# The last pair of tiles in its own instruction order, with its last FFN tile finished in two halves

**Profiler page.** One profiled execution on the slowest core, in us unless ns is written; L12 is line 12 of the kernel. 1 busy time (PEld: TensorE's weight loads), 2 busy tenths in 40 slices (PEclk: granted clock), 3 DMA queues, 4 the chain that ended last, 5 costly groups with the idle time before them and its releaser, 6 DMA issues.

```text
span 1041.6 us, 23026 instructions; the slowest of 8 cores (1033.9 to 1041.6 us)
## 1 busy us (share of the span) xinstructions
PE 967.3 (93%) x8660; PEld 656.6 (63%) x8660; DVE 720.8 (69%) x883; ACT 418.1 (40%) x614; POOL 235.9 (23%) x279
## 2 busy tenths in 40 slices
PE   2797759999999999999999999999999999999887
PEld 1575346675767576767666675757576766667563
DVE  5767877767585758676767667585758676777462
ACT  2554624343352535252434344353435252434331
POOL 0021131403132322213130403132322313130211
PEclk9899879999999999999999999999999999999998
DMA  9642310101101020202020101101020202010001
GB/s 268 201 111 68 93 54 2 61 22 42 42 24 61 3 80 2 82 2 81 3 81 2 61 23 41 42 23 61 2 82 2 82 2 82 2 42 3 21 21 41
DMA packets 14845, 52.47 MB, mean 50 GB/s; under 512 B 1553, under 2 KB 1809, under 8 KB 14737
## 3 DMA queue, kind: packets, MB, share of 16 engines
q1 hardware_dynamic: 14738, 51.00, 15.1%
HBM read 34.22 MB, written 16.78 MB: 49 GB/s over the span
## 4 chain that ended last, share of the span: by engine, by line
PE 84%; DVE 5%; ACT 4%; issue 3%; DMA 3%; SPq 1%; POOL 0%; DVEq 0%; ACTq 0%; POOLq 0%
PE ps_A L394 40%; PE ps_A L422 11%; PE ps_A L425 10%; PE ps_T L374 8%; PE ps_T L441 3%; PE ps_B L471 3%; PE ps_S L454 3%; PE ps_B L482 3%; DMA wqA<-wq 2%; DMA wst<-wrb 1%; PE ps_A L410 1%; ACT junk L734 1%; DVE sM L901 0%; ACT uX L728 0%; PE ps_all L505 0%
## 5 line engine op out<-in xcount | busy, mean ns | idle before, releaser
L394 PE MATMUL ps_A<-wMX,pU 128*128 128x512 f16 x992 | 231.7, 382 | 2.6 <-ACT pU L672 2.6
L394 PE MATMUL ps_A<-wMY,pV 128*128 128x512 f16 x992 | 229.5, 379 | 0.0
L394 PEld LDWEIGHTS ps_A<-wMX,pU 128*128 128x128 f16 x992 | 93.8, 98 | 106.6 <-issue 6.0
L328 POOL TENSOR_TENSOR R<-R,sbias 128x1024 f32<-128x1024 f32 x64 | 151.1, 2371 | 41.2 <-DVE nA L841 20.7
L394 PEld LDWEIGHTS ps_A<-wMY,pV 128*128 128x128 f16 x992 | 94.7, 98 | 101.3
L690 ACT ACTIVATE sX<-sM 128x1024 f16<-128x1024 f32 x64 | 67.7, 1057 | 190.8 <-DVE sM L901 139.9
L889 DVE SCALAR_TENSOR_TENSOR qY<-ps_A,qX 128x512 f16<-128x512 f32 x64 | 44.3, 692 | 134.8 <-ACT qX L681 134.8
L422 PE MATMUL ps_A<-qU,wQX 128*128 128x256 f16 x1024 | 134.5, 275 | 2.8 <-DVE qV L856 2.8
L320 POOL TENSOR_SCALAR rstd<-mv 128x1 f32<-128x1 f32 x64 | 12.3, 193 | 542.4 <-ACT sqj L718 542.3
L425 PE MATMUL ps_A<-qV,wQY 128*128 128x256 f16 x1024 | 133.6, 274 | 0.0
L422 PEld LDWEIGHTS ps_A<-qU,wQX 128*128 128x128 f16 x1024 | 98.3, 99 | 20.8 <-issue 3.0
(11 more groups left out here) (99 smaller groups left out, 1373.8 us busy)
## 6 DMA issues: line engine op xcount, KB each, us to landing
R<-x SPq DMA_DIRECT2D x32, 512.0 KB, 3.6
out<-R SPq DMA_DIRECT2D x32, 512.0 KB, 2.7
wqA<-wq SPq DMA_DIRECT2D x8, 512.0 KB, 7.8
wst<-wra SPq DMA_DIRECT2D x4, 512.0 KB, 10.8
wst<-wrb SPq DMA_DIRECT2D x4, 512.0 KB, 12.8
wst<-wia SPq DMA_DIRECT2D x4, 512.0 KB, 13.4
wst<-wib SPq DMA_DIRECT2D x4, 512.0 KB, 15.2
tst<-tab SPq DMA_DIRECT2D x2, 1024.0 KB, 15.3
```

What stands on the lines that cost most here:

```text
L328: gp.tensor_tensor(r[:, :], r[:, :], sbias[:, :], op=ALU.add).then_inc(m_b[k], 1)
L394: last = pe.matmul(ps_A[a][:, 512 * h:512 * (h + 1)], plane[:, 128 * kb:128 * (kb + 1)], w[:, 1024 * kb + 512 * h:1024 * kb + 512 * (h + 1 ...
```

**Starting point.**

| what | before |
|---|---|
| time, median of 3 | 1041.5 us |
| profiled execution, its own time | 1043.12 us |
| span of its slowest core (core 4) | 1041.6 us |
| spans of the other cores | 1033.9 to 1038.0 us |
| TensorE busy (matmul) | 967.3 us, 93% |
| VectorE, ScalarE, GpSimd busy | 720.8, 418.1, 235.9 us |
| TensorE share of the chain that ended last | 84% |
| granted clock (1 is 2.4 GHz), 978 to 981 us; 981 to 985 us | 1.00; 0.60 |
| granted clock, 1013.5 to 1018.5 us; 1018.5 to 1022.5 us | 0.50; 0.50 |
| granted clock, 1022.5 to 1037 us | 0.99 |
| granted clock, 128 to 142 us; 142 to 146 us; 146 to 150 us | 0.52; 0.56; 1.00 |
| store of one 512 KB tile, from issue to landing | 2.6 us at the end |

**Reference program.**

```python
def ffn(x):                       # w = w_freq_real + i w_freq_imag
    y = real(ifft(einsum('bnd,do->bno', fft(x, axis=-1), w), axis=-1))
    return y + bias
def attn(x):                      # 16 heads of 64, k = v = x, no softmax
    q = heads(x @ queries_weight)
    return merge(tril(q @ heads(x)^T) @ heads(x))

x = x + 0.5 * ffn(layernorm(x))
x = x + attn(layernorm(x))
x = x + 0.5 * ffn(layernorm(x))
```

**Change tried.** The last turn (P = NP - 1) is written out by itself on TensorE. FFN parts are now eighths of a product. In the last turn the FFN of a is kept back so that its last quarter comes after the transpose of b1; the queries use the two ps_A buffers the other way round (`qbank`), start without waiting for a's FFN to be added, and the FFN of b goes to ps_A[1], with its last two eighths on either side of the value product of b1's first half. VectorE takes `ve_rest(2, b1)` ahead of a's add, and `ve_att(b1, 0)` ahead of the normalization of a1. After it the transpose of the last tile stands in the middle of the FFN of the tile before, and the last FFN is computed, added and stored in two halves of 512 columns. In the first turn (P = 0) the transposes of a2 and b2 each stand behind two query blocks more than before.

```diff
+        def qbank(P, half):
+            return 1 - half if P == NP - 1 else half
-            for g in range(NG):
+            for g in range(NG - 1):
                 sy.wait_ge(m_e[3], g + 1)
...
+            for h in range(2):
+                sy.wait_ge(m_eh, h + 1)
+                sy.dma_start(d_out[128 * (NG - 1):T, 512 * h:512 * (h + 1)],
+                             R[(NG - 1) % NSLOT][:, 512 * h:512 * (h + 1)]
+                             ).then_inc(m_doh, 16)
...
                 if part == 0:
                     pe.wait_ge(m_pu[k], g + 1)
-                if part == 2:
+                if part == 4:
                     pe.wait_ge(m_pv[k], g + 1)
-                plane, w = ((pU[i], wMX), (pV[i], wMY))[part // 2]
-                for kb in range(4 * (part % 2), 4 * (part % 2) + 4):
+                plane, w = ((pU[i], wMX), (pV[i], wMY))[part // 4]
+                for kb in range(2 * (part % 4), 2 * (part % 4) + 2):
                     for h in range(2):
                         last = pe.matmul(ps_A[a][:, 512 * h:512 * (h + 1)],
                                          plane[:, 128 * kb:128 * (kb + 1)],
                                          w[:, 1024 * kb + 512 * h:1024 * kb + 512 * (h + 1)],
                                          start=(part == 0 and kb == 0),
-                                         stop=(part == 3 and kb == 7))
-                if part == 3:
+                                         stop=(part == 7 and kb == 7))
+                if part == 7:
                     last.then_inc(m_f[k], 1)
+
+        def pe_ffn_halves(pe, g, a):
+            i = RPOS[3, g] % 3
+            pe.wait_ge(m_pu[3], g + 1)
+            for h in range(2):
+                for n, (plane, w) in enumerate(((pU[i], wMX), (pV[i], wMY))):
+                    if n == 1 and h == 0:
+                        pe.wait_ge(m_pv[3], g + 1)
+                    for kb in range(8):
+                        last = pe.matmul(ps_A[a][:, 512 * h:512 * (h + 1)],
+                                         plane[:, 128 * kb:128 * (kb + 1)],
+                                         w[:, 1024 * kb + 512 * h:1024 * kb + 512 * (h + 1)],
+                                         start=(n == 0 and kb == 0), stop=(n == 1 and kb == 7))
+                last.then_inc(m_fh, 1)
...
             for ob in blocks:
-                slot = ps_A[ob // 4][:, 256 * (ob % 4):256 * (ob % 4 + 1)]
+                slot = ps_A[qbank(P, ob // 4)][:, 256 * (ob % 4):256 * (ob % 4 + 1)]
...
-            for P in range(NP):
+            for P in range(NP - 1):
                 a, b, a1, b1, a2, b2 = [2 * P - 2 + i for i in range(6)]
-                more = P < NP - 1
                 if P:
                     pe.wait_ge(m_e[1], a1 + 1)
-                    pe_ffn(pe, 3, a, 0, (0, 1))
+                    pe_ffn(pe, 3, a, 0, range(4))
                     pe_t_read(pe, 2, a1)
                     pe_transpose(pe, 3, b, nA[1])
-                    pe_ffn(pe, 3, a, 0, (2, 3))
+                    pe_ffn(pe, 3, a, 0, range(4, 8))
                     pe_t_read(pe, 3, b)
                 else:
                     pe_t_read(pe, 2, a1)
                 pe_transpose(pe, 2, b1, n2[1])
-                if P and more:
+                if P:
                     pe.wait_ge(m_e[1], b1 + 1)
-                    pe_ffn(pe, 3, b, 1, (0, 1))
+                    pe_ffn(pe, 3, b, 1, range(4))
                 pe_t_read(pe, 2, b1)
-                if more:
+                if P:
                     pe_transpose(pe, 1, a2, nA[0])
-                if P and more:
-                    pe_ffn(pe, 3, b, 1, (2, 3))
-                if P == 0:
+                    pe_ffn(pe, 3, b, 1, range(4, 8))
+                    pe.wait_ge(m_e[3], a + 1)
+                else:
                     pe.wait_ge(m_qx, 8)
                     pe.wait_ge(m_qy, 8)
                     pe.wait_ge(m_e[1], 1)
-                else:
-                    pe.wait_ge(m_e[3], a + 1)
                 pe_query(pe, P, (0, 1))
-                if more:
+                if P:
                     pe_t_read(pe, 1, a2)
                     pe_transpose(pe, 1, b2, nA[1])
+                else:
+                    pe_transpose(pe, 1, a2, nA[0])
                 pe_query(pe, P, (2, 3))
-                if P == 0 or not more:
+                if P:
+                    pe.wait_ge(m_e[3], b + 1)
+                else:
+                    pe_t_read(pe, 1, a2)
+                    pe_transpose(pe, 1, b2, nA[1])
                     pe.wait_ge(m_e[1], b1 + 1)
-                else:
-                    pe.wait_ge(m_e[3], b + 1)
                 pe_query(pe, P, (4,))
-                if more:
-                    pe_t_read(pe, 1, b2)
+                pe_t_read(pe, 1, b2)
                 pe_score(pe, a1, 0)
                 pe_query(pe, P, (5, 6))
                 pe.wait_ge(m_ma, 4 * P + 1)
...
-                    pe_state(pe, b1)
-                else:
-                    pe_ffn(pe, 3, b, 0, (3,))
+                pe_ffn(pe, 1, a2, 0, range(6, 8))
+                pe_state(pe, b1)
                 pe_value(pe, b1, 0)
-                if more:
-                    pe.wait_ge(m_px, 4 * P + 4)
-                    pe.wait_ge(m_py, 4 * P + 4)
-                    pe_ffn(pe, 1, b2, 1, (0,))
+                pe.wait_ge(m_px, 4 * P + 4)
+                pe.wait_ge(m_py, 4 * P + 4)
+                pe_ffn(pe, 1, b2, 1, range(2))
                 pe_value(pe, b1, 1)
                 pe.wait_ge(m_ma, 4 * P + 4)
                 pe_transpose(pe, 3, a1, nA[0])
-                if more:
-                    pe_ffn(pe, 1, b2, 1, (1, 2))
-                    pe_t_read(pe, 3, a1)
-                    pe_transpose(pe, 2, a2, n2[0])
-                    pe_ffn(pe, 1, b2, 1, (3,))
+                pe_ffn(pe, 1, b2, 1, range(2, 6))
+                pe_t_read(pe, 3, a1)
+                pe_transpose(pe, 2, a2, n2[0])
+                pe_ffn(pe, 1, b2, 1, range(6, 8))
+
+            P = NP - 1
+            a, b, a1, b1 = [2 * P - 2 + i for i in range(4)]
+            pe.wait_ge(m_e[1], a1 + 1)
+            pe_ffn(pe, 3, a, 0, range(4))
+            pe_t_read(pe, 2, a1)
+            pe_transpose(pe, 3, b, nA[1])
+            pe_ffn(pe, 3, a, 0, range(4, 6))
+            pe_t_read(pe, 3, b)
+            pe_transpose(pe, 2, b1, n2[1])
+            pe_ffn(pe, 3, a, 0, range(6, 8))
+            pe_t_read(pe, 2, b1)
+            pe.wait_ge(m_e[1], b1 + 1)
+            pe_query(pe, P, (0, 1, 2, 3))
+            pe.wait_ge(m_e[3], a + 1)
+            pe_query(pe, P, (4,))
+            pe_score(pe, a1, 0)
+            pe_query(pe, P, (5, 6))
+            pe.wait_ge(m_ma, 4 * P + 1)
+            pe_score(pe, b1, 0)
+            pe_query(pe, P, (7,))
+            pe_state(pe, a1)
+            pe_ffn(pe, 3, b, 1, range(2))
+            pe.wait_ge(m_ma, 4 * P + 2)
+            pe_score(pe, a1, 1)
+            pe_ffn(pe, 3, b, 1, range(2, 4))
+            pe_value(pe, a1, 0)
+            pe.wait_ge(m_ma, 4 * P + 3)
+            pe_score(pe, b1, 1)
+            pe_ffn(pe, 3, b, 1, range(4, 6))
+            pe_value(pe, a1, 1)
+            pe_ffn(pe, 3, b, 1, (6,))
+            pe_value(pe, b1, 0)
+            pe_ffn(pe, 3, b, 1, (7,))
+            pe_value(pe, b1, 1)
+            pe.wait_ge(m_ma, 4 * P + 4)
+            pe_transpose(pe, 3, a1, nA[0])
             pe.wait_ge(m_px, 4 * NP)
             pe.wait_ge(m_py, 4 * NP)
-            pe_ffn(pe, 3, NG - 2, 1, range(4))
-            pe_t_read(pe, 3, NG - 2)
-            pe_transpose(pe, 3, NG - 1, nA[1])
+            pe_ffn(pe, 3, a1, 0, range(4))
+            pe_t_read(pe, 3, a1)
+            pe_transpose(pe, 3, b1, nA[1])
+            pe_ffn(pe, 3, a1, 0, range(4, 8))
             pe.wait_ge(m_e[3], NG - 2)
-            pe_ffn(pe, 3, NG - 1, 0, range(4))
+            pe_ffn_halves(pe, b1, 1)
...
 
                 se.wait_ge(m_o, 4 * P)
             se.activation(qX[:, 512 * b:512 * (b + 1)],
-                          ps_A[b // 2][:, 512 * (b % 2):512 * (b % 2 + 1)], AF.Copy,
+                          ps_A[qbank(P, b // 2)][:, 512 * (b % 2):512 * (b % 2 + 1)], AF.Copy,
...
                 if P:
                     ve_rest(ve, 3, b)
+                    if not more:
+                        ve_rest(ve, 2, b1)
                     ve_ffn(ve, 3, a, 0)
                 if more:
...
+                if P and more:
                     ve_rest(ve, 2, b1)
...
                 ve_score(ve, b1, 1)
                 if more:
                     ve_ffn(ve, 1, a2, 0)
-                else:
-                    ve_ffn(ve, 3, b, 0)
-                if more:
                     ve.wait_ge(m_t[1], a2 + 1)
-                ve_norm(ve, 3, a1, nA[0])
-                ve_att(ve, b1, 0)
-                if more:
+                    ve_norm(ve, 3, a1, nA[0])
+                    ve_att(ve, b1, 0)
                     ve_state(ve, b1)
                     ve.wait_ge(m_st, a1 + 1)
```

(79 more changed lines are left out.)

**Estimate beforehand.** TensorE was taken to bound the kernel, with total work unchanged. The end's 11.5 us, less 1 us for a clock fall, plus 1 us from the first turn, gave 11.5 us gained: 1030.0 us, range 1026.5 to 1034.5 us.

**Outcome.** The edit saved 1.0% of the run time.

The kernel after takes 1031.06 us (median of 4 runs, lowest 1029.84), the kernel before 1041.62 us: a ratio of 0.9898 with a 95% interval of 0.9879 to 0.9918. The forecast was 1030.0 us with a range of 1026.5 to 1034.5. On a second chip the two kernels took 1030.86 and 1040.77 us, ratio 0.9896 (0.9877 to 0.9916). The ratios are of fast runs: in one of the four runs of the kernel after, which took 1076.64 us, and in one of its four on the second chip (1090.03 us) the cores of one die showed a lower clock.

The account below looks back on a forecast made before the run.

Parts of the forecast that it names:

- The first step of the forecast: Wherever TensorE waits in the last turn the end moves by as much, and each long wait brings microseconds at half clock.
- The front: Last turn, TensorE's 2.8 us wait for qV: becomes two gaps of about 0.7 us, gaining 1.3 us of wait.
- The wait for b1's add: Last turn, TensorE's 3.1 us wait for the add of b1's first half: about 0.9 us stays, 2.2 us gained.
- The second pU wait: Second of the two 1.3 us pU waits: disappears behind half an FFN, gaining 1.3 us.
- The last add and store: End of the kernel: last add shrinks from 1.28 us to a half, last store to 256 KB, gaining about 1.2 us.
- The clock: Last turn, no clock drop after the two long waits: 1.7 us gained at the qV wait, 3.8 us after b1's add.
- The 1 us held back for a fall of the clock in the gaps that stay: Gaps left around the value product and first pU lie close together and may lower the clock: about 1 us less gain.
- The first turn: The 7.38 us wait for nA is filled, the next transpose's wait grows to about 3 us, losing clock: 1 us gained.
- The way to the other side: Waits merely move along the dependent chain through VectorE and the clock falls at each: about 1043 us; slower given 0.02.

**Why the prediction was right, and which of its terms were off.**

The forecast was 1030.0 us, measured were 1031.06 us. The main cause is as forecast: TensorE bounds the last turn (with the two last FFNs), and the change shortens it on every core by filling its waits, from 58.60 to 54.94 us up to the last add and by another 1.37 us behind it; 1.0 to 1.9 us come from the first turn; and the core that had lost the clock after its waits of 2.8 and 3.1 us, 5.42 us on the slowest core of the profiled execution, no longer does. The 3.66 us are shown part by part: the front, the middle and the end of the order, each put back alone, cost 0.51, 1.80 and 1.36 us on cores that kept the clock. The first step of the forecast, that each long wait is followed by microseconds at half clock, is too strong: five of eight cores kept the full clock. Term by term:

- **The front (forecast 1.3 us of wait).** This step missed. Keeping a quarter FFN for this place was to leave two gaps of about 0.7 us; measured were 1.0 us for pV and 1.1 us for qV, and the order is worth 0.51 us: with the front alone put back the last turn took 55.45 us against 54.94 us. The pV step stands behind a normalization on VectorE that waits for GpSimd, so TensorE was done with its quarter 1 us before it, and the other quarter stood behind the next transpose; that quarter (1.7 us) is shorter than the way from the transpose through qU to qV (2.8 us from 975.99 to 978.78).
- **The wait for b1's add (2.2 us).** The wait fell from 3.1 to 0.9 us as said, since VectorE now makes this add ahead of b's add and of a1's normalization. The order gave 1.80 us: with the middle alone put back the last turn took 56.74 us, against 54.94 us, on the core that kept its clock. Part of the 0.4 us that are missing lies in the transposes behind it: they start at 1008.60, 0.15 us after the normalization of a1 (1007.64 + 0.81), and its rstd comes no earlier than with the middle put back, 4.86 us after the start of a1's second value product in both.
- **The second pU wait (1.3 us).** Right: with the last transpose put back behind the whole FFN all eight cores took 1.36 us more.
- **The last add and store (1.2 us).** From the start of the last add to the end of the span it was 4.57 to 4.68 us on the eight cores of before and is 3.21 to 3.25 us: 1.37 us in the mean. The add takes 0.75 in place of 1.28 us, the store 2.0 in place of 2.6 us to landing.
- **The clock (5.5 us).** The size was right for the one core that was read: 5.42 us. It was taken from that core as if it belonged to the kernel. Five of eight cores lost nothing in the same execution. With filler matmuls in the two long waits of the kernel before, nothing else changed, all eight cores took 58.60 to 58.62 us for the last turn; on the four cores that can be compared this was worth 2.2 us in the mean and 2.6 us in the slowest. In the time, which is the slowest of eight cores, the term held in part: on the second chip the slowest core gained 10.7 us where the mean core gained 9.0 us. Without the 5.0 us from the last turn on and the 1.0 to 1.9 us of the first, 3.8 to 4.7 us of these 10.7 us are left for the clock and the spread of the cores, an estimate from these numbers.
- **The 1 us held back for a fall of the clock in the gaps that stay.** It wasn't needed in the last turn: all eight cores of after stood within 54.93 and 54.99 us in one execution and within 54.94 and 54.97 us in another, with gaps of at most 1.3 us.
- **The first turn (1 us).** It gives 1.0 to 1.9 us. The mechanism was as said, two query blocks in the wait of 7.38 us for nA, while the next transpose starts at the same place (150.94 against 150.83 us). The expected loss of the clock there was met on core 4 (granted 0.50 from 149.1 to 152.5 us), but it cost nothing up to the score: the stretch was 13.54 us there and 13.52 us on core 0, because a wait of 1.50 us for qY behind it took it up. In the old order such a fall does cost: with the first turn alone put back two of eight cores had it and took 17.1 us.
- **The way to the other side**, waits that only move and a clock that falls at each of them, to 1043 us: the front wait did move in part, by 2.1 of 2.8 us, but the two pieces let no clock fall.

The terms for core 4 of before sum to 0.51 + 1.80 + 1.36 + 1.37 + 5.42 = 10.5 us, with the 1.9 us of its first turn 12.4 us; the spans of the slowest cores of the two profiled executions differ by 12.3 us, the medians by 10.6 us. That the forecast gain of 11.5 us lies within 1 us of the median's is in part luck, as errors cancel: the front (1.3 for 0.51 us), the middle (2.2 for 1.80 us) and the clock were put too high, the first turn (1 for up to 1.9 us) too low, and 1 us was taken off for a loss that didn't come.

Cores with the same program and the same two waits of 2.8 and 3.1 us took 58.60 or up to 64.02 us, and where the granted clock had fallen to 0.50 it came back to 1.00 while TensorE worked. This agrees with the Trainium skill, page "TensorE: Matmul & The Clock Gate", section "What's actually happening": the throttled level is the default, activity releases it, and the same kernel can come out differently from run to run by the phase in which its work falls. That the phase is what chose the cores here, no run shows. With the two waits filled by 10 and 12 matmuls whose results are thrown away, the clock stayed at 1.00 on all eight cores, so useless work does this service too. The Trainium skill, same page, section "HAM oscillation — how this bites in real kernels", advises restructuring a loop so that all K-tiles of one M-tile (all products of one block of rows) are done before TensorE waits for the DMA, and the clock stays up; here the waits were for VectorE, and the order that filled them kept the clock at 1.00.

The gain of the mean core on the second chip is 9.0 us. Of it 5.0 us are the last turn and the last add and store at full clock. The two other parts were measured on the third chip: 2.2 us for the clock in the last turn (with the waits filled), and an estimated 1.9 us for the first turn, falls of the clock included. Together this is 9.1 us, but from two chips. In the one profiled execution of before the loss of clock in the last turn is 1.3 us in the mean of eight cores ((5.42 + 3.13 + 1.58) / 8), so its size is not the same in every execution. What the halves of the last add and store give apart from each other wasn't tried.

**What to carry to other kernels.**

Where TensorE bounds a stage and waits for a chain of the other engines, look first at what the releasing engine does just ahead of the result that is waited for: moving b's add and a normalization behind it, with an eighth of an FFN between the two value products, turned a 3.1 us wait into two of 0.4 us. Keep independent matmul pieces for exactly these places, in pieces as long as the chain they cover; one that is too short (1.7 us for 2.8 us) gives only part. When the time is that of the slowest of several cores, read the stage on all cores: what one core shows may be a loss that the others don't have, and a sum from the slowest core mixes both.

**What the runs showed of the hardware that was not expected.**

- A single wait of 3.1 us of TensorE made the granted clock fall to 0.50 on six of eight cores in one execution (the order in the middle of the last turn put back) and on two of eight in another (the kernel before); one of 2.8 us on three of eight both in the kernel before and with the front of the last turn put back. Two waits of 1.0 and 1.1 us with 2.8 us of work between them did so on none of sixteen.
- A fall behind the 3.1 us wait cost between 1.6 and 3.6 us (58.36 and 60.35 against 56.74 us, with the middle of the last turn put back, on the cores that can be compared), by how long the clock stayed at 0.50: 3.4 us on the core of the first figure, 10.2 us on that of the second.
- A fall can be free: in the first turn of after one core had it and reached the next score after the same 13.5 us, as VectorE was the later one there. With the transposes of the first turn back at their old places the same fall cost 1.7 us (17.1 against 15.5 us).
- On the third chip a third level was seen, 0.81, in stretches of 15 us; on the second chip it came only before 130 us, on the first not at all. With the filler matmuls in the kernel before, cores 2 and 3 stood at 0.81 from 828 to 838 us while cores 0 and 4 stood at 1.00, and core 0 at 0.81 from 884 to 894 us while cores 2, 3 and 4 stood at 1.00. The page "TensorE: Matmul & The Clock Gate" of the Trainium skill, section "Seeing it yourself", names such a level as a peak-current limit that takes the whole die and holds while the load lasts; here two cores of a die had it and the others didn't at the same time of their spans, and it ended after 15 us under the same load, so the measurement differs.
